# Building an adjacency matrix from one-hots: one comparison for four span one-hots, the edge weight multiplied in by GpSimd

**Trace summary.** How to read it: one execution, slowest core, us unless ns; L and a number is a source line. 1 busy time by engine, 2 the same in 40 slices (tenths; PEclk the granted TensorE clock), 3 DMA queues, 4 the chain that set the end, 5 groups by cost and what they waited for, 6 DMA issues and landing times. The chain is left out here.

```text
span 7555.1 us, 86117 instructions
## 1 busy us (share of the span) xinstructions
PE 5066.7 (67%) x21628; PEld 3356.8 (44%) x21677; DVE 2842.8 (38%) x6162; ACT 1117.7 (15%) x2691; POOL 2221.8 (29%) x2417
## 2 busy tenths in 40 slices
PE   3511969659783597755454965554877969898954
PEld 2410547314771256733222843222767844444433
DVE  4260679201323004244445944445943220202052
ACT  2210235000220002210000120000123220101020
POOL 3356010540244401425553215553300410000014
PEclk9999999769796697977776976777988989999966
DMA  0000023223561223637774827675721644243323
GB/s 14 1 1 1 1 93 139 81 66 120 160 199 65 77 90 123 195 122 228 219 218 137 273 86 224 216 222 160 254 67 40 191 153 153 101 139 115 115 69 114
DMA packets 484296, 952.76 MB, mean 126 GB/s; under 512 B 112617, under 2 KB 292436, under 8 KB 481686
## 3 DMA queue, kind: packets, MB, share of 16 engines
q1 hardware_dynamic: 324614, 633.98, 24.9%
q0 software_dynamic: 114208, 281.05, 12.8%
q10 hardware_dynamic: 45296, 35.56, 1.6%
HBM read 733.91 MB, written 216.46 MB: 126 GB/s over the span
## 5 line engine op out<-in xcount | busy, mean ns | idle before, releaser
L1173 PE MATMUL banks<-ring,xn 128*128 128x512 f32 (+1 forms) x3500 | 1443.9, 568 | 397.6 <-issue 276.9
L1173 PEld LDWEIGHTS banks<-ring,xn 128*128 128x128 f32 x3500 | 644.2, 195 | 1198.0 <-issue 1181.4
L1909 PE MATMUL banks<-agg,hotT 128*128 x1664 | 687.0, 519 | 633.6 <-issue 623.9
L1000 POOL DMA_INDIRECT rows<-pairs,idxr x832 | 804.7, 967 | 640.5 <-DVE scores L1888 373.2
L1909 PEld LDWEIGHTS banks<-agg,hotT 128*128 128x128 f32 x1664 | 319.7, 237 | 949.2 <-issue 945.1
L382 POOL DMA_INDIRECT dst_table<-nodes_pay,nodes_row x392 | 380.0, 969 | 817.5 <-DVEq L1147 478.9
L382 POOL DMA_INDIRECT bin_table<-bins_pay,bins_row x392 | 402.3, 1026 | 592.1 <-ACTq L783 206.8
L1882 DVE TENSOR_TENSOR prod<-banks,rows 128x512 f32<-128x512 f32 x416 | 267.9, 686 | 811.3 <-PE banks L1909 640.7
L1643 PE MATMUL banks<-second,hT 128*128 x1544 | 391.6, 393 | 45.4 <-DVE yr L1689 19.3
L1628 PE MATMUL banks<-xT,w1r 128*128 128x128 f32 x3088 | 403.1, 283 | 12.3 <-DVE xT L1681 7.1
L2162 PE MATMUL banks<-msg,hot 128*128 128x264 f32 x1664 | 384.3, 392 | 16.7 <-DVE msg L2132 16.2
(11 more groups left out here) (355 smaller groups left out, 6931.4 us busy)
## 6 DMA issues: line engine op xcount, KB each, us to landing
ring<-adjacency SPq DMA_DIRECT2D x145, 1280.0 KB
spill<-rows SPq DMA_DIRECT2D x208, 512.0 KB
rows<-spill SPq DMA_DIRECT2D x208, 512.0 KB
w1r<-in_L_ffn_W SPq DMA_DIRECT2D x114, 512.0 KB
adjacency<-strips SPq DMA_DIRECT2D x13, 3200.0 KB
w1r<-in_L_ffn_w SPq DMA_DIRECT2D x65, 512.0 KB
rows<-home_rows SPq DMA_DIRECT2D x35, 640.0 KB
ring<-adjacency SPq DMA_DIRECT2D x25, 640.0 KB
```

The costliest lines, as they stand in the source:

```text
L1000: nc.gpsimd.indirect_dma_start(rows[:, row, :], None, table, bass.IndirectOffsetOnAxis(ap=idxr[:, at + g:at + g + 1], axis=0))\
L1173: last = nc.tensor.matmul(K.ps[2 * (g % 2) + o][:, 0:wd], x[:, t * D + o * P:t * D + (o + 1) * P], ring.buffer[:, n % R, 0:wd // cols, q * ...
L1909: last = nc.tensor.matmul(K.ps[2 + 2 * (jj % 2) + g // 2][:, g % 2 * D:(g % 2 + 1) * D], hotT[:, jj % 2, g * P:(g + 1) * P], tile_of(q, t) ...
```

**Timings so far.**

| what | value |
|---|---|
| time, median of 3 runs (lowest to highest) | 7547.13 us (7526.02 to 7561.16) |
| span of the profiled execution | 7555.1 us |
| first lane comparison to last matmul of the stage | 1014.8 to 1362.3 us |
| busy in 1100 to 1200 us: PE / DVE / ACT / POOL | 95.44 / 99.05 / 58.25 / 0.00 us |
| granted TensorE clock in 1100 to 1200 us | 1.00 |
| matmul records of the stage (two to a piece) | 1440, busy 332.3 us |
| in 7300 to 7400 us, another stage: PE busy, granted clock | 54.23 us, 0.64 |
| in 4300 to 4400 us, another stage: PE busy, granted clock | 72.79 us, 0.87 |

**Task.**

```python
h = x[src] * edge_weight[:, None]
agg = segment_sum(h, dst, 3125)     # = A @ x, with A[dst, src] += edge_weight
```

**Modification.** VectorE compares the four span one-hots of a quad in one operation of 1,024 columns, without the weight. GpSimd multiplies the quad's four lane one-hots (512 columns) in place by the weight, once VectorE has made them; TensorE waits for both.

```diff
                     nc.vector.tensor_tensor(lanes[:, j, :, :], K.iota[:, 0:P].unsqueeze(1).broadcast_to([P, 4, P]),
-                                            pay3[:, bass.ds(4 * i, 4), 1].unsqueeze(2).broadcast_to([P, 4, P]), ALU.is_equal)
-                    for q in range(4):
-                        last = nc.vector.tensor_scalar(spans[:, j, q, :], K.iota[:, 0:SPAN_S],
-                                                       pay[:, bass.ds(12 * i + 3 * q, 1)],
-                                                       pay[:, bass.ds(12 * i + 3 * q + 2, 1)], ALU.is_equal, ALU.mult)
-                    last.then_inc(placed, 1)
+                                            pay3[:, bass.ds(4 * i, 4), 1].unsqueeze(2).broadcast_to([P, 4, P]),
+                                            ALU.is_equal).then_inc(laned, 1)
+                    nc.vector.tensor_tensor(spans[:, j, :, :], K.iota[:, 0:SPAN_S].unsqueeze(1).broadcast_to([P, 4, SPAN_S]),
+                                            pay3[:, bass.ds(4 * i, 4), 0].unsqueeze(2).broadcast_to([P, 4, SPAN_S]),
+                                            ALU.is_equal).then_inc(placed, 1)
...
+            @block.gpsimd
+            def _(pool):
+                def step(i, j, k):
+                    pool.wait_ge(laned, i + 1)
+                    nc.gpsimd.tensor_tensor(lanes[:, j, :, :], lanes[:, j, :, :],
+                                            pay3[:, bass.ds(4 * i, 4), 2].unsqueeze(2).broadcast_to([P, 4, P]),
+                                            ALU.mult).then_inc(loaded, 1)
+
+                steps(pool, QUADS, RQ, 0, step)
...
                     pe.wait_ge(placed, i + 1)
+                    pe.wait_ge(loaded, i + 1)
```

More of the change, by code:

```diff
@@ L1021, in build_adjacency @@
         strips = st.sb("strips", [P, HELD * SPAN_S])
-        cleared, placed, summed, evacuated, copied = (
-            st.sem(x) for x in ("cleared", "placed", "summed", "evacuated", "copied"))
+        cleared, laned, loaded, placed, summed, evacuated, copied = (
+            st.sem(x) for x in ("cleared", "laned", "loaded", "placed", "summed", "evacuated", "copied"))
         stored = [st.sem(f"stored{h}") for h in range(2)]
```

**Predicted.** VectorE was taken to bound the build stage: 1.77 + 1.2 = about 3.0 us a quad, taken as 3.1 us with handing over and clock, +210 us over 180 quads. Forecast 7757 us, range 7690 to 7850 us.

**After the run.** Slower: a run takes 1.4% more time than it did.

| | before | after |
|---|---|---|
| median time, 5 runs each (lowest to highest) | 7554.09 us (7526.02 to 7564.18) | 7669.71 us (7656.55 to 7672.03) |
| span of the profiled execution | 7555.1 us | 7670.3 us |
| first to last matmul of the stage | 1017.1 to 1362.3 us, 345.2 us | 1016.9 to 1481.4 us, 464.5 us |
| the same, over 180 quads | 1.92 us | 2.58 us |
| busy in 1100 to 1200 us: PE / DVE / POOL | 95.44 / 99.05 / 0.00 us | 77.23 / 100.00 / 71.78 us |

The ratio is 1.0142, 95% interval 1.0123 to 1.0161: slower. The two medians of the table alone would give 1.0153. The stage grew by 119 us and the span by 115 us, so the loss lies in the stage alone.

The account below looks back on a forecast made before the run.

Parts of the forecast that it names:

- What bounds the stage: Build stage: VectorE sets the pace, busy 99% of the time against TensorE's 95%; a quad takes 1.92 us.
- VectorE alone at 1.77 us a quad: Build stage without GpSimd's cost: 0.61 + 1.16 us; TensorE's 1.85 us limits the gain to some 15 us in all.
- The engines take turns: Build stage: GpSimd's multiplication and VectorE's two-SBUF-operand comparisons seem not to run at once, so their times are added.
- The multiplication at 1.1 to 1.25 us plus handing over: GpSimd, 512 columns at 2.18 ns each; about 1.2 us a quad added to VectorE's 1.77 us, plus handing over.
- Up to 0.3 us more for a lower clock: Build stage: TensorE busy about 60%, granted clock elsewhere 0.64 to 0.87; slower matmuls may add that much a quad.
- The sum: Build stage: 1.77 + 1.2 = about 3.0 us a quad, taken as 3.1 us, +210 us in all.
- The other side: Engines overlap, GpSimd reading between VectorE's operations; TensorE paces at 1.85 us, about 7532 us; within 0.5% had 11%.

**Why the prediction missed: the engines take turns, but the multiplication cost VectorE less than was added.**

**The main cause.** The changed kernel is 1.4% slower (ratio 1.0142, 1.0123 to 1.0161; 7554.09 to 7669.71 us) because GpSimd's multiplication and VectorE's comparisons did not run at once while both comparison operands lay in SBUF, the on-chip memory that holds lanes, spans and weights. The multiplication takes 0.84 us out of VectorE's time in each of 180 quads, and VectorE sets the pace. With the multiplication left out the kernel took 7549.26 us, the time of before. With all the work kept and the row of column numbers, which both comparisons read, moved to PSUM (the memory of TensorE's sums, which then had seven banks instead of eight), it took 7558.56 us, again the time of before (ratio 1.001, 0.9995 to 1.0025). The multiplication's record was then 1.05 us and the lanes comparison's 0.69 us, against 1.84 and 1.53 us in the changed kernel. These records agree with the Trainium skill, "SBUF — State Buffer", section "Who interferes with whom": a VectorE instruction with two SBUF inputs contends with a GpSimd instruction that reads SBUF, as its second input comes through a read interface that the two share, and the lock is exclusive.

**What bounds the stage: right.** VectorE was said to set the pace. It was busy 99% before and 100% after; a quad (four pieces; 180 of them) went from 1.92 to 2.58 us, and 0.66 us times 180 is 119 us, against 115.6 us in the medians. (The 347/180 of the prediction is 1.93, not 1.92; 345.2/180, from first to last matmul, is 1.92.)

**VectorE alone at 1.77 us a quad: right.** The prediction took 0.61 us for the lanes and 1.16 us for the wide comparison. With the multiplication left out a quad took VectorE 1.74 us, and TensorE then held it at 1.89 us. So one operation for four is worth 0.18 us of VectorE's time a quad, of which 0.03 us show. Up to 15 us had been forecast for this part alone; the stage got 5 us shorter (345.2 to 340.2 us), and the 7 us between the medians are within the noise.

**The engines take turns: right in both directions, but not for the whole of the record.** The prediction read this from a GpSimd copy that took 0.76 us instead of 0.21 us beside a comparison, and from a VectorE copy that lasted until a GpSimd operation ended. In the changed kernel the multiplication's record is 1.84 us; with the span comparison left out it is 1.04 us. The lanes comparison's is 1.53 us, and 0.69 us without the multiplication. So each stands still for the other, but the 0.84 us that VectorE lost is less than the 1.04 us of the multiplication alone.

**The multiplication at 1.1 to 1.25 us plus handing over, all of it added to VectorE's time: this is the step that failed.** It was too large in two ways. The price came from one operation of 3,200 columns, 6.97 us, or 2.18 ns a column; here 512 columns took 1.04 us alone, 0.16 us less than the 1.2 us of the sum. And the whole record was added, where only 0.84 us of it cost VectorE anything, another 0.20 us. With 256 columns multiplied the cost was 0.42 us, so the cost is about 1.64 ns a column with no fixed part, and handing over cost nothing that can be seen. The 0.20 us seem to be the multiplication's start, which passes while VectorE is still at work: after the end of the span comparison it took 0.90 us more with 512 columns and 0.48 us with 256. No run isolated this. Why the 3,200-column operation was slower by the column stays open. It took 6.97 to 6.99 us in the traces of all runs. Its second operand was a row of 128 numbers, repeated, where here it is one weight repeated 128 times; no run tried whether that matters.

**Up to 0.3 us more for a lower clock: did not come.** The prediction took 0.1 us for it and for the handing over together. TensorE was busy 77% of 1100 to 1200 us, not 60%, and the granted clock was 1.00; only in 1400 to 1500 us, where the stage ended, was it 0.93.

**The sum.** Predicted 1.77 + 1.2, rounded up to 3.0, and 0.1 for clock and handing over: 3.1 us. Measured 1.74 + 0.84 = 2.58 us. Of the difference of 0.52 us the multiplication has 0.36, clock and handing over 0.10, VectorE's own operations 0.03 and the rounding 0.03. Times 180 it is 94 us; the forecast of +210 us lay 94 us above the measured +116 us, and the time fell 20 us below the range. The low end of the range stands for about 2.7 us a quad. From the 7547 us and 1.92 us a quad that the forecast started from, VectorE's forecast 1.77 us and the 1.04 us that the multiplication takes alone make 2.81 us, about 7707 us, which is inside the range; with the 0.84 us that it cost they make 2.61 us, about 7671 us, which is below it. So the range had room for the wrong rate, but not for a cost smaller than the record.

**The other side.** Overlap of the two engines was named as the way to no change, at about 7532 us. It did not happen with both operands in SBUF. It did with one in PSUM, and then gave 7558.56 us.

**What to carry to other kernels.**

Work moved to GpSimd beside a saturated VectorE need not be free. Where VectorE's operations read two SBUF tensors (`tensor_tensor`), or are SBUF-to-SBUF operations with one tensor and two scalars to a partition (`tensor_scalar`) like the four here, expect most of GpSimd's time to be added to VectorE's: 0.84 of 1.04 us, and 0.71 of 1.04 us. A shared operand that fits in a spare PSUM bank let both run with `tensor_tensor`, and is worth trying first; with the `tensor_scalar` operations the loss only fell from 1.7% to 1.2%. The sign of such a stall is a longer record on an engine that shows no wait. Price it from an operation of like size and like operands, and let the low end of the range stand for a cost below the full record.

**What the runs showed that was not expected.**

- The form with one SBUF tensor and two scalars to a partition collides too. Keeping the old four compare-and-multiply operations and adding the multiplication gave 7683.66 us (ratio 1.0166, 1.0127 to 1.0204) and 2.63 us a quad; in the quad read closely one span operation took 1.14 us instead of 0.40 us, and 1.17 us was the longest of all 720.
- Those same operations with the row of column numbers in PSUM never stood still (535 to 584 ns in all 720), but took 0.57 us each instead of 0.40 us, and the kernel 7636.17 us (ratio 1.0119, 1.0099 to 1.0138). The 512- and 1,024-column `tensor_tensor` comparisons took 0.69 and 1.22 us from either memory. The Trainium skill, "VectorE: DVE Perf Modes", section "Mode 2×_2P — use both read ports for one tensor", describes a mode for `tensor_scalar` that streams one SBUF tensor over both read ports, and is not to be had from PSUM or for `tensor_tensor`. The collision from SBUF and the two durations, 0.40 and 0.57 us, agree with that; no run here turned the mode off by other means.
- With the changed kernel's column numbers in PSUM a quad took 2.00 us, not the 1.89 us of the kernel without the multiplication. VectorE waited 37.2 us for TensorE in the stage, against 19.4 us. One bank fewer and the longer way through GpSimd came together, and were not told apart.
